# A new order for the opening and the closing of a conditioned linear layer with a clamped low-rank part

**Profiler page.** How to read it: one execution, slowest core, us unless ns; L and a number is a source line. 1 busy time by engine, 2 the same in 40 slices (tenths; PEclk the granted TensorE clock), 3 DMA queues, 4 the chain that set the end, 5 groups by cost and what they waited for, 6 DMA issues and landing times. The chain is left out here.

```text
span 943.2 us, 15151 instructions
## 1 busy us (share of the span) xinstructions
PE 917.3 (97%) x4888; PEld 790.1 (84%) x4888; DVE 571.8 (61%) x889; ACT 355.5 (38%) x694; POOL 338.9 (36%) x326
## 2 busy tenths in 40 slices
PE   7979999999999999999999999999999999999995
PEld 5768888888888888888888888888888888888884
DVE  3976555656555656555656555656555656555653
ACT  4443433433432433432433432433432433432431
POOL 1353323443323443323443323443323443323442
PEclk9989999999999999999999999999999999999998
DMA  9022112222112222112222112222112222112201
GB/s 328 13 71 92 45 72 92 92 69 91 45 69 92 92 69 91 46 69 92 92 69 91 46 69 92 92 69 91 46 69 92 92 69 91 46 69 92 93 23 67
DMA packets 32455, 75.16 MB, mean 80 GB/s; under 512 B 12729, under 2 KB 13754, under 8 KB 32442
## 3 DMA queue, kind: packets, MB, share of 16 engines
q1 hardware_dynamic: 32120, 74.93, 22.3%
q10 hardware_dynamic: 322, 0.07, 0.0%
HBM read 41.42 MB, written 33.55 MB: 79 GB/s over the span
## 5 line engine op out<-in xcount | busy, mean ns | idle before, releaser
L410 ACT CAST y_hi<-mix_ps 128x512 fp32r<-128x512 f32 x128 | 75.5, 591 | 320.9 <-PE mix_ps L776 320.9
L340 POOL TENSOR_TENSOR stats<-stats 128x1 f32<-128x1 f32 x32 | 17.7, 554 | 455.6 <-ACT squares L457 455.6
L617 DVE TENSOR_TENSOR s_lo<-s,s_hi 128x512 fp32r<-128x512 f32 x124 | 134.3, 1103 | 4.2
L776 PEld LDWEIGHTS mix_ps<-mixer,x_in 128*128 128x128 f32 x1024 | 125.6, 193 | 12.4 <-issue 6.9
L776 PE MATMUL mix_ps<-mixer,x_in 128*128 128x128 f32 x1024 | 126.7, 277 | 6.0 <-DMA mixer<-in_L_cond_weights_dram 3.4
L326 POOL TENSOR_TENSOR z<-z,x_in 128x512 f32<-128x512 f32 x64 | 82.8, 1294 | 118.6 <-ACT squares L438 118.6
L596 DVE TENSOR_TENSOR y_lo<-mix_ps,y_hi 128x512 fp32r<-128x512 f32 x128 | 87.9, 687 | 55.4 <-ACT s L416 41.2
L423 ACT CAST s_hi<-s 128x512 fp32r<-128x512 f32 x124 | 76.6, 618 | 114.2 <-POOL s L314 97.9
L789 PE MATMUL b_ps<-w_hi,y_hi 128*128 128x512 f32 x256 | 101.1, 395 | 6.4 <-DVE z L682 6.4
L789 PE MATMUL b_ps<-w_lo,y_hi 128*128 128x512 f32 x256 | 100.7, 393 | 0.0
L789 PE MATMUL b_ps<-w_hi,y_lo 128*128 128x512 f32 x256 | 100.3, 392 | 0.0
(11 more groups left out here) (110 smaller groups left out, 1846.1 us busy)
## 6 DMA issues: line engine op xcount, KB each, us to landing
x_in<-in_x_dram SPq DMA_DIRECT2D x64, 512.0 KB, 3.7
out_dram<-z SPq DMA_DIRECT2D x64, 512.0 KB, 2.7
w_hi_raw<-in_L_ffn_W_dram SPq DMA_DIRECT2D x8, 256.0 KB, 6.8
w_lo_raw<-in_L_ffn_W_dram SPq DMA_DIRECT2D x8, 256.0 KB, 7.3
mixer<-in_L_cond_weights_dram SPq DMA_DIRECT2D x124, 16.0 KB, 2.1
a_lo_raw<-in_L_ffn_A_dram SPq DMA_DIRECT2D x1, 512.0 KB, 8.5
bias<-in_L_ffn_b_dram SPq DMA_DIRECT2D x1, 512.0 KB, 8.2
b_lo_raw<-in_L_ffn_B_dram SPq DMA_DIRECT2D x1, 512.0 KB, 8.1
```

Of the source, the lines that this page charges most:

```text
L340: nc.gpsimd.tensor_tensor(stat(NORM_Z, 1), stat(Z_SQ, 1), half, ALU.pow).then_inc(norm_z_ready[1], 1)
L410: nc.scalar.copy(y_part(y_hi, r, h), mixed(h)).then_inc(y_hi_ready, 1)
L617: nc.vector.tensor_tensor(s_lo[:, n, :, :], s_raw(n), s_hi[:, n, :, :].bitcast(fp32), ALU.subtract).then_inc(s_lo_ready, 1)
L776: made = nc.tensor.matmul(mix_ps[:, h, k * P:(k + 1) * P], x_in[:, slot, (h * HC + k) * P:(h * HC + k + 1) * P], mixer[:, r, :], start=Tru ...
```

**Old kernel.**

- time, median of 3: 945.18 us (944.28 to 945.48)
- the profiled execution's own time: 945.04 us
- its span: 943.2 us
- TensorE matmul busy: 917.3 us (97%)
- VectorE busy: 571.8 us (61%)
- ScalarE, GpSimd busy: 355.5, 338.9 us

**Reference program.**

```python
# x: 128 x 64 x 1024 f32, condition: 128 ids below 16, weights: 16 x 64 x 64
y = einsum('bct,bcd->bdt', x, weights[condition])     # "mix"
z = einsum('bsd,od->bso', y, W) + b                   # W: 1024 x 1024
u = einsum('bsd,edr->ebsr', y, A)                     # A: 8 x 1024 x 16
m = einsum('ebsr,ero,e->bso', u, B, p_scores)
gamma = minimum(0.5 * norm(z) / (norm(m) + 1e-6), 1)  # norms over the last axis
out = x + z + gamma * m
```

**Change tried.** At the beginning, the ids of the first two tiles are read from the input in DRAM into registers by the two queues that load the mixers; `mixer` is zeroed by VectorE; tile 1 is mixed into the banks of `m`; two chunks of W11 are loaded by ScalarE's queue; eight warm-up matmuls run in place of twelve. VectorE's list of pairs 0 and 1 is put in another order, and takes over the first residuals, S1, S4 and the difference of the biases from GpSimd. At the end VectorE does the last `residual1` first, then z12, then the others, and the last tile is finished and stored in two halves.

```diff
@@ SyncE
-            for r in range(2):
-                sp.dma_start(x_in[:, r, :], x_tiles[r]).then_inc(x_loaded[r], 16)
-            load_w(W11)
+            sp.dma_start(x_in[:, 0, :], x_tiles[0]).then_inc(x_loaded[0], 16)
+            sp.wait_ge(mixer_zeroed, 1)
+            sp.dma_start(first_mixer(0, 0), cond_block(first_condition(sp, 0, 0))).then_inc(mixer_loaded[0], 16)
+            sp.dma_start(x_in[:, 1, :], x_tiles[1]).then_inc(x_loaded[1], 16)
+            sp.dma_start(first_mixer(1, 0), cond_block(first_condition(sp, 1, 0))).then_inc(mixer_loaded[1], 16)
+            load_w(W11, (2, 3))
             load_w(W12)
+            sp.dma_start(cond_ids[:, :], condition.rearrange("(o n) -> o n", o=1)).then_inc(ids_loaded, 16)
...
-            sp.wait_ge(out0_ready, PAIRS)
-            sp.dma_start(out_tiles[TILES - 2], z0[:, 1, :]).then_inc(out0_stored, 16)
+            for h, c in enumerate((lo, up_)):
+                sp.wait_ge(out0_ready, PAIRS + h)
+                sp.dma_start(out_tiles[TILES - 2][:, c], z0[:, 1, c]).then_inc(out0_stored, 16)
@@ new helpers
+        def mixed_1(h):
+            return m_ps[:, h * H:(h + 1) * H].rearrange("p (k n) -> p k n", k=HC)
+        def first_condition(engine, t, q):
+            n = t * PER + q
+            return engine.value_load(condition.rearrange("(o n) -> o n", o=1)[:, n:n + 1], min_val=0, max_val=E - 1)
@@ GpSimd, the end
             norm_z1(PAIRS - 1)
             norm_m(PAIRS - 1, 1)
-            residual1(PAIRS - 1, 3)
             norm_m(PAIRS - 1, 0)
             norm_z0(PAIRS - 1)
-            residual0(PAIRS - 1, 1, 1)
@@ ScalarE, the beginning
+            act.dma_start(first_mixer(0, 1), cond_block(first_condition(act, 0, 1))).then_inc(mixer_loaded[0], 16)
+            for k in range(2):
+                act.dma_start(raw11[:, k, :], w_blocks[W11][k]).then_inc(w_loaded[W11][k], 16)
+            act.dma_start(first_mixer(1, 1), cond_block(first_condition(act, 1, 1))).then_inc(mixer_loaded[1], 16)
@@ VectorE, the list after z22 of pair 0
-            split_y(1, 0, 1)
-            split_t(T2)
+            split_t(T4, 0)
+            split_t(T4, 1)
             split_y(1, 1, 0)
             make_s3(1, True)
             split_y(1, 1, 1)
             make_s2(1, True)
-            split_t(T1)
-            split_t(T3)
+            split_t(T2, 0)
+            bias_p1(1, 1)
+            dve.wait_ge(z1_squared, 1)
+            nc.vector.tensor_tensor(z1[:, :], z1[:, :], x_in[:, 1, :], ALU.add).then_inc(residual1_ready, 1)
+            make_gamma(0, 1)
+            add_m1(0)
+            split_t(T2, 1)
+            split_s(1, S2)
+            dve.wait_ge(s2_made, 1)
+            nc.vector.tensor_tensor(s14[:, 0, :, :], s23[:, 0, :, :], s14[:, 0, :, :], ALU.add).then_inc(s1_made, 1)
+            split_t(T1, 0)
+            make_z11(1, 1)
+            split_t(T1, 1)
+            nc.vector.tensor_tensor(bias[:, 2, :], bias[:, 0, :], bias[:, 1, :], ALU.subtract
+                                    ).then_inc(bias_difference_ready, 1)
+            split_s(1, S3)
+            split_s(1, S1)
+            nc.vector.tensor_tensor(s14[:, 1, :, :], s14[:, 1, :, :], s23[:, 0, :, :], ALU.subtract).then_inc(s4_made, 1)
+            split_t(T3, 0)
             dve.wait_ge(bias_difference_ready, 1)
+            add_p4_bias(1)
+            dve.wait_ge(z12_squared, 1)
+            nc.vector.tensor_tensor(z0[:, 0, :], z0[:, 0, :], x_in[:, 0, :], ALU.add).then_inc(residual0_ready, 2)
+            split_t(T3, 1)
+            make_u2(1, 1)
+            split_s(1, S4)
@@ VectorE, the end
+            dve.wait_ge(z1_squared, PAIRS)
+            nc.vector.tensor_tensor(z1[:, :], z1[:, :], x_in[:, 3, :], ALU.add).then_inc(residual1_ready, 1)
+            make_z12(PAIRS - 1, 1)
             make_gamma(PAIRS - 1, 1)
             add_m1(PAIRS - 1)
-            make_z12(PAIRS - 1, 1)
+            dve.wait_ge(z12_squared, PAIRS)
+            nc.vector.tensor_tensor(z0[:, 1, up_], z0[:, 1, up_], x_in[:, 2, up_], ALU.add).then_inc(residual0_ready, 1)
             make_gamma(PAIRS - 1, 0)
-            add_m0(PAIRS - 1, 1, m_last_ps)
+            dve.wait_ge(gamma_ready[0], PAIRS)
+            dve.wait_ge(residual0_ready, 2 * PAIRS)
+            for c in (lo, up_):
+                nc.vector.scalar_tensor_tensor(out=z0[:, 1, c], in0=m_last_ps[:, c], scalar=stat(GAMMA, 0),
+                                               in1=z0[:, 1, c], op0=ALU.mult, op1=ALU.add).then_inc(out0_ready, 1)
```

More of the change, by code:

```diff
@@ L46, in conditioned_clamped_low_rank_linear_kernel @@
     XR = X * R
-    WARM = 12
+    WARM = 8
     STEPS = PAIRS // 2
@@ L233, in mixed, with first_mixer, cond_block @@
             return mix_ps[:, h, :].rearrange("p (k n) -> p k n", k=HC)
+        def mixed_1(h):
[3 more added lines that the diff above has]
+            return engine.value_load(condition.rearrange("(o n) -> o n", o=1)[:, n:n + 1], min_val=0, max_val=E - 1)
+        def first_mixer(t, q):
+            return mixer[q * C:(q + 1) * C, t, q * C:(q + 1) * C]
+        def cond_block(e):
+            return cond_w[:, bass.ds(e, 1), :].rearrange("c e d -> c (e d)")
         def s_raw(n):
@@ L248, in load_mixer, with load_w @@
                                  ).then_inc(mixer_loaded[r], 16)
-            def load_w(n):
-                for k in range(HC):
+            def load_w(n, chunks_of_w=range(HC)):
+                for k in chunks_of_w:
                     sp.dma_start(raw[n][:, k, :], w_blocks[n][k]).then_inc(w_loaded[n][k], 16)
-            for r in range(2):
-                sp.dma_start(x_in[:, r, :], x_tiles[r]).then_inc(x_loaded[r], 16)
-            load_w(W11)
+            sp.dma_start(x_in[:, 0, :], x_tiles[0]).then_inc(x_loaded[0], 16)
[4 more added lines that the diff above has]
+            load_w(W11, (2, 3))
             load_w(W12)
+            sp.dma_start(cond_ids[:, :], condition.rearrange("(o n) -> o n", o=1)).then_inc(ids_loaded, 16)
             load_w(W21)
@@ L261, in _ @@
             load_w(W22)
-            sp.dma_start(bias[:, 0:2, :], b.rearrange("(o h n) -> o h n", o=1, h=2).to_broadcast([P, 2, H])
-                         ).then_inc(bias_loaded, 16)
             sp.dma_start(p_col, p_scores.rearrange("(e o) -> e o", o=1).unsqueeze(1)
@@ L266, in _ @@
             sp.dma_start(b_raw, bm.rearrange("e r o -> (e r) o")).then_inc(bm_loaded, 16)
+            sp.dma_start(bias[:, 0:2, :], b.rearrange("(o h n) -> o h n", o=1, h=2).to_broadcast([P, 2, H])
+                         ).then_inc(bias_loaded, 16)
             for r in range(2):
@@ L298, in _ @@
             sp.dma_start(out_tiles[TILES - 1], z1[:, :]).then_inc(out1_stored, 16)
-            sp.wait_ge(out0_ready, PAIRS)
-            sp.dma_start(out_tiles[TILES - 2], z0[:, 1, :]).then_inc(out0_stored, 16)
-            sp.wait_ge(out0_stored, 16 * PAIRS)
+            for h, c in enumerate((lo, up_)):
+                sp.wait_ge(out0_ready, PAIRS + h)
+                sp.dma_start(out_tiles[TILES - 2][:, c], z0[:, 1, c]).then_inc(out0_stored, 16)
+            sp.wait_ge(out0_stored, 16 * (PAIRS + 1))
             sp.wait_ge(out1_stored, 16 * PAIRS)
@@ L345, in norm_m @@
                 nc.gpsimd.tensor_tensor(stat(NORM_M, r), stat(M_SQ, r), half, ALU.pow).then_inc(norm_m_ready[r], 1)
-            nc.gpsimd.memset(mixer[:, :, :], 0.0).then_inc(mixer_zeroed, 1)
+            nc.gpsimd.memset(squares[:, :], 0.0).then_inc(idle_set, 1)
             nc.gpsimd.memset(half, 0.5).then_inc(half_set, 1)
-            nc.gpsimd.memset(squares[:, :], 0.0).then_inc(idle_set, 1)
             pool.wait_ge(half_set, 1)
-            pool.wait_ge(bias_loaded, 16)
-            nc.gpsimd.tensor_tensor(bias[:, 2, :], bias[:, 0, :], bias[:, 1, :], ALU.subtract
-                                    ).then_inc(bias_difference_ready, 1)
             def step(i, first, last):
@@ L358, in step @@
                     opening = first and j == 0
-                    if not opening:
+                    if first and j == 1:
+                        norm_z1(0)
+                        norm_m(0, 1)
+                        norm_z0(0)
+                    elif not opening:
                         norm_z1(p - 1)
@@ L366, in step @@
                         make_s4(p)
-                    residual0(p, j, 0)
                     if not opening:
+                        residual0(p, j, 0)
                         norm_m(p - 1, 0)
@@ L373, in _, with split_w, split_t, split_y @@
             norm_m(PAIRS - 1, 1)
-            residual1(PAIRS - 1, 3)
             norm_m(PAIRS - 1, 0)
             norm_z0(PAIRS - 1)
-            residual0(PAIRS - 1, 1, 1)
         @block.scalar
         def _(act):
[L381 to L391, removed]
+            def split_w(n, chunks_of_w=range(HC)):
+                for k in chunks_of_w:
                     act.wait_ge(w_loaded[n][k], 16)
                     nc.scalar.copy(w_hi[:, n, k, :], raw[n][:, k, :]).then_inc(w_hi_ready, 1)
[L395 to L407, removed]
```

(197 more changed lines are left out.)

**Estimate beforehand.** The prediction took TensorE to set the pace (917.3 of 943.2 us busy), with gains only in the first pairs and after the last matmul: 945.2 - 4 - 3, about 938.0 us, range 933.0 to 942.0.

**Outcome.** The edit hardly moved the run time (-0.49%).

The changed kernel took 941.2 us (median of 8 runs, 939.34 to 943.0) where the kernel before took 945.64 us (8 runs, 944.28 to 947.74): a ratio of 0.9951, 95% interval 0.9941 to 0.9962, so 4.4 us or 0.5% faster.

A forecast was written before the change was run, and what follows sets the result against it.

The forecast's parts named there:

- The end, forecast 3 us: After the last matmul: with z12 first and both residuals on VectorE, the last add ends at 937.2 instead of 940.2.
- the store in halves: At the very end of the span: halving the last store gives a few tenths of a us.
- Tile 4 will hold up TensorE: Pair 0's late residual on VectorE delays tile 4's load and mixers, landing near 66.5; TensorE waits 8 to 10 us.
- The beginning, forecast 4 us: First pairs: tile 4's mix at about 66.5 instead of 72.86, 6.4 us gained, about 2.5 taken back, leaving about 4.
- the half clock: After TensorE's wait for tile 4: a new stretch at half clock takes back about 2.5 us.
- its strongest rival: VectorE, with the added residuals, loads tile 4 8 us later than placed, eating both gains: 946 us; no separate chance given.

**Why the prediction was right on the whole, and wrong about where.**

**The cause of the measured outcome.** The 4.4 us (0.5%) come almost wholly from the end. From the last matmul's end to the end of the span the kernel before needs 11.5 us, the changed one 7.8 (3.7 less), while the last matmul ends only 1.0 us earlier. With the new end alone the kernel took 942.21 us against 946.13 (ratio 0.996); with the new beginning alone 945.19 (ratio 0.9985, interval 0.9972 to 0.9999).

**The end, forecast 3 us: right, somewhat small.** The forecast put the last add's end 3 us earlier and gave the store in halves a few tenths more, which its sum left out. It was right that GpSimd's residual of 2.34 us held up VectorE's add and that z12, VectorE's add of the last product to tile 0, stood behind it. From the last matmul to the last add's end 8.5 us became 5.3, 3.2 less, and the tail from the start of the last add to the span's end shrank from 4.29 to 3.94 us with the halves. Putting the residuals back on GpSimd in the changed kernel cost 0.9 us of the 3.7 (8.6 us from the last matmul to the end, in one trace). The other 2.9 us are z12 starting 0.03 us after the last matmul instead of 3.46, and the store in halves.

**Tile 4 will hold up TensorE: right.** The forecast said that the residual of pair 0, moved to VectorE and put late in its list, would hold back the load of tile 4 and its mixers, and that TensorE would wait there for 8 to 10 us and then run at half clock. It did: the residual ended at 65.10, the mix began at 69.62 after 8.2 us idle, and the granted clock was 0.50 from 70 to 72 us, that is 1.2 GHz of 2.4. A lead of 11.6 us at the product ahead of that mix shrank to 1.0. With that one residual moved ahead of the second half of T2's split the kernel took 931.68 us, 9.5 us less, with no wait above 0.4 us there: the beginning's lead exists, and the place of this one job gives it back.

**The beginning, forecast 4 us: wrong by 3, and this is the step that failed.** The sum had the mix of tile 4 at 66.5 instead of 72.86, 6.4 us earlier, less 2.5 for the half clock. The mix came at 69.62, 3.2 us earlier; the half clock took 2.2 of that, close to the forecast, and 1.0 was left. The mis-sized term is thus the time of that mix, and it hangs on the residual, which the forecast had end at 60.5, "as before". It ended at 65.10 (in the kernel before at 59.74, 58.40 + 1.34). Only because mix and residual stood 4.5 us apart and not 6.0 did the error shrink from 4.6 to 3.1. The outcome went 4.6 of the 8 us down the way that the forecast named as its strongest rival, a VectorE so late that tile 4 is loaded later.

Why the residual was late is shown in part. The first product was to begin some 4 us earlier. It began at 16.34 against 16.60, so 0.26 us were gained, and VectorE's list began late with it. The chain that ended last, of the changed kernel between 1 and 14 us, shows why (start, duration):

```profile
1.14 1.87 ACTq L241
...
4.05 0.59 ACTq L490
...
6.00 2.33 ACTq L241
...
9.33 3.72 DMA mixer<-in_L_cond_weights_dram
```

Each id read from DRAM into a register (L241) holds its queue for about 3 us (1.14 to 4.05, 6.00 to 9.33), and what stands behind it in the queue waits too: SyncE's load of W began at 8.73 us (1.64 in the kernel before, 2.90 in the new order without the id reads). With the four ids replaced by constants (so that the first two tiles are mixed with other weights) the first product started at 13.82, the residual ended at 62.55, and the kernel took 937.48 us, 3.7 us less; the two traces differ by 2.3 us at the last matmul. With the old loads of ids and W put back it took 940.7 us, no more than the changed kernel. The new way to the ids removed one wait and made another of the same size. So the register loads explain 2.5 of the 4.6 us by which the residual was late. Even without them the first product is 2.8 us earlier than before and not 4, as tile 1's second mixer, asked for at 3.13, landed only at 10.29. Another 1.1 us is in VectorE's difference of the biases, which took 1.78 us beside an add of GpSimd where it took 0.68 in the kernel with the residual moved ahead. Where the last 1 us comes from stays open.

The Trainium skill's page "DMA: Bandwidth & Descriptors", section "Latency and other measured facts", gives `tensor_load` a floor of about 600 ns. The longest pieces of the two id reads here, 1.87 and 2.33 us, are three to four times that, so the floor is no guide to what such a read costs in this place.

**The sum.** Forecast: 4 us from the beginning and 3 from the end, 938.0 us, in a range of 933.0 to 942.0. Measured: 1.0 and 3.7 in the traces, 941.2 us. The direction and the range held, the latter with 0.8 us to spare; the beginning was mis-sized by 3 us. The forecast put no price on a register load from DRAM, nor on the delay that it puts on the loads behind it in the queue, and that is the largest part of the miss that the runs show.

**What to carry to other kernels.**

When a job moves to another engine's list, look for what its completion releases: the last residual of a tile frees an input slot, and its place in the list sets when the next load starts (moving that one job here was worth 9.5 us, more than the whole change). A lead built up early is worth only what passes the next late load; compare the start of the same matmul in both traces, point by point, to see where it is given back. A register load that saves one transfer may hold its whole queue for longer than the transfer took, so count what is issued behind it.

**What the runs showed of the hardware that had not been expected.**

VectorE and GpSimd slow each other, and either may be the loser. In the kernel before, four splits of T (128x1024, both inputs in SBUF) took 6.87 us in a row with GpSimd busy beside them, where the changed kernel needs 1.21 or 1.22 us for one; and GpSimd's difference of the biases (128x512) took 9.44 us beside VectorE's splits of W. The same pair of instructions, an add on GpSimd and the difference of the biases, now on VectorE, can be compared in two traces. First the changed kernel, then the one with pair 0's residual moved ahead of the second half of T2's split:

```profile
58.43 1.45 POOL L345 TENSOR_TENSOR z<-z,x_in 128x512 f32<-128x512 f32 x1 [6.13 <-ACT squares L446]
58.65 1.78 DVE L761 TENSOR_TENSOR bias<-bias 128x512 f32<-128x512 f32 x1
```
```profile
61.17 5.00 POOL L345 TENSOR_TENSOR z<-z,x_in 128x512 f32<-128x512 f32 x1 [7.27 <-ACT squares L446]
61.38 0.68 DVE L763 TENSOR_TENSOR bias<-bias 128x512 f32<-128x512 f32 x1
61.98 1.29 DVE L632 TENSOR_TENSOR s_lo<-s,s_hi 128x512 fp32r<-128x512 f32 x2
```

In the first VectorE pays: its subtraction takes 1.78 us instead of 0.68, GpSimd's add 1.45 where its mean is 1.295. In the second GpSimd pays: its add takes 5.00 us under a string of VectorE subtractions. The Trainium skill's page "SBUF — State Buffer", section "Who interferes with whom", says that a VectorE instruction with two SBUF inputs contends with a GpSimd one that reads SBUF, and that the order of issue decides who is blocked. That the two contend these rows bear out, though no run was made to isolate it. The order they do not bear out: in both traces GpSimd's add is recorded 0.2 us ahead of the subtraction, and the loser is another each time. So from the start times in a profile it could not be told here who would pay.
